# A product moved from GpSimd to VectorE in the main loop of a state-space, attention and expert layer

**Trace summary.** One profiled execution on the slowest core, in us unless ns is written; L12 is line 12 of the kernel. 1 busy time (PEld: TensorE's weight loads), 2 busy tenths in 40 slices (PEclk: granted clock), 3 DMA queues, 4 the chain that ended last, 5 costly groups with the idle time before them and its releaser, 6 DMA issues. The chain is left out here.

```text
span 1487.6 us, 19927 instructions
## 1 busy us (share of the span) xinstructions
PE 1191.8 (80%) x6200; PEld 385.5 (26%) x6201; DVE 1098.8 (74%) x1993; ACT 1052.8 (71%) x1355; POOL 429.3 (29%) x243
## 2 busy tenths in 40 slices
PE   3578399999999398988788988899888795844992
PEld 1333122222222011111111111111111113734991
DVE  6887499999999377787577877788777683861442
ACT  3667399999999299888788987888888791011230
POOL 0012200000000243454344544444553440117044
PEclk9889555555555599999899999999999997856996
DMA  5368821111111699999999999999999967302233
GB/s 159 118 224 284 265 79 43 37 35 37 43 44 22 164 255 229 240 228 224 247 218 240 233 245 247 227 236 224 242 235 225 214 170 195 111 2 80 67 92 99
DMA packets 109020, 244.53 MB, mean 164 GB/s; under 512 B 19744, under 2 KB 52064, under 8 KB 105568
## 3 DMA queue, kind: packets, MB, share of 16 engines
q1 hardware_dynamic: 101456, 236.62, 62.0%
q0 software_dynamic: 2048, 4.20, 1.0%
q10 hardware_dynamic: 5424, 2.56, 0.7%
HBM read 199.82 MB, written 43.52 MB: 164 GB/s over the span
## 5 line engine op out<-in xcount | busy, mean ns | idle before, releaser
L858 ACT ACTIVATE main_prob<-main_score 128x1024 f32<-128x1024 f32 x512 | 490.5, 1030 | 45.6 <-PE main_score L873 45.2
L836 POOL TENSOR_TENSOR main_state<-main_u,main_b_rows 128x1024 f32<-128x1024 f32 x128 | 311.4, 2433 | 391.8 <-DMA main_u<-u 391.7
L921 DVE TENSOR_TENSOR_SCAN main_state<-main_decay,main_state 128x1024 f32<-128x1024 f32 x128 | 292.3, 2284 | 154.6 <-POOL main_state L836 113.4
L873 PE MATMUL main_score<-q_stack,k_stack 96*128 96x512 bf16 x1024 | 301.7, 399 | 117.3 <-ACT main_prob L858 106.5
L661 ACT ACTIVATE max_over<-max_gap 128x512 f32<-128x512 f32 x512 | 305.3, 597 | 29.8 <-PE max_second L649 22.6
L648 PE MATMUL max_gap<-max_k_max,max_q_max 32*128 32x512 bf16 x512 | 296.6, 581 | 24.5 <-DMA max_k_max<-k_gap_parts 22.7
L669 DVE CUSTOM_DVE_ANT_0 max_over<-max_second,max_over 128x512 f32<-128x512 f32 x512 | 313.0, 686 | 4.3 <-ACT max_over L661 4.3
L649 PE MATMUL max_second<-max_k_max,max_q_max 32*128 32x512 bf16 x512 | 307.8, 602 | 0.0
L886 PE MATMUL main_head_out<-main_prob,main_v_cols 128*32 128x512 f32 x2048 | 283.0, 625 | 0.7 <-ACT main_prob L858 0.6
L928 DVE TENSOR_TENSOR main_state<-main_state,main_c_rows 128x1024 f32<-128x1024 f32 x128 | 213.7, 1670 | 3.3
L850 ACT ACTIVATE main_decay<-main_dt,a_rates 128x1024 f32<-128x1024 f32 x128 | 143.9, 1124 | 74.6 <-DVE main_state L921 51.1
(11 more groups left out here) (153 smaller groups left out, 932.9 us busy)
## 6 DMA issues: line engine op xcount, KB each, us to landing
main_dt<-dt SPq DMA_DIRECT2D x128, 512.0 KB, 11.2
main_u<-u SPq DMA_DIRECT2D x128, 512.0 KB, 11.2
k_stack<-k_parts SPq DMA_DIRECT2D x48, 192.0 KB
q_stack<-q_parts SPq DMA_DIRECT2D x16, 576.0 KB
max_q_max<-q_parts SPq DMA_DIRECT2D x32, 256.0 KB
zgate<-proj_zg SPq DMA_DIRECT2D x8, 512.0 KB, 4.5
xconv<-proj_xc SPq DMA_DIRECT2D x8, 512.0 KB, 5.1
dt<-proj_dt SPq DMA_DIRECT2D x8, 512.0 KB, 4.3
```

The lines of the kernel that those rows point to most:

```text
L836: pool.tensor_tensor(state[n % RING][:], u[n % SPREAD][:], b_rows[i // HALVES % 2][:], ALU.mult).then_inc(ub_done, 1)
L858: act.activation(prob[step % PROBS][:, x % 2 * 2:x % 2 * 2 + 2, :], score[x % 2][:], ACT.Exp, scale=SCALE).then_inc(exp_done, 1)
L873: mm = pe.matmul(score[x % 2][:, k, :], k_stack[g][:, h * SEQ + m * P:h * SEQ + (m + 1) * P], q_stack[g][:, h * SEQ + c * HALF:h * SEQ + ( ...
L921: dve.tensor_tensor_scan(h[:], decay[:], h[:], 0.0, ALU.mult, ALU.add).then_inc(scan_done, 1)
```

**Starting point.**

| what | value |
|---|---|
| median of three runs | 1495.64 us (1493.35 to 1496.06) |
| the profiled execution's own time | 1489.33 us |
| its span | 1487.6 us |
| VectorE busy over the span | 1098.8 us (74%) |
| ScalarE busy | 1052.8 us (71%) |
| TensorE busy | 1191.8 us (80%) |
| GpSimd busy | 429.3 us (29%) |
| stretch 820 to 920 us: VectorE, ScalarE, TensorE, GpSimd busy | 77.42, 85.26, 85.55, 46.05 us |
| the same stretch: DMA share, bytes moved, granted clock | 0.97, 243 GB/s, 0.95 |

**Computes.**

```python
def step(h, inp):
    dt_t, B_t, C_t, x_t = inp
    dA = jnp.exp(dt_t[:, :, None] * A[None])
    h = dA * h + (dt_t * x_t)[:, :, None] * B_t[:, None, :]
    y_t = jnp.sum(h * C_t[:, None, :], axis=-1)
    return (h, y_t)
...
attn = jnp.einsum('bhnd,bhmd->bhnm', q, k) * (1.0 / np.sqrt(DK))
attn = jax.nn.softmax(attn, axis=-1)
y = jnp.einsum('bhnm,bhmd->bhnd', attn, v)
```

**Modification.** The product of u and B for tile n + 1 is made by VectorE, in its order between the scan of tile n and the copy of sums or product with C that follow. GpSimd keeps the copies of v alone. The wait for the rows of B and C moves with the product; the semaphores that free the buffers are the same.

```diff
@@ gpsimd
-            for n in range(ALL_TILES):
-                i, at = n // TILES_I, n % TILES_I
-                if n == 0:
-                    spread_v(0, 0)
-                pool.wait_ge(u_loaded[n % SPREAD], 16 * (n // SPREAD + 1))
-                if n % (HALVES * TILES_I) == 0:
-                    pool.wait_ge(bc_loaded, 32 * (i // HALVES + 1))
-                if n >= RING:
-                    pool.wait_ge(pair_summed, (n - RING) // 2 + 1)
-                pool.tensor_tensor(state[n % RING][:], u[n % SPREAD][:], b_rows[i // HALVES % 2][:], ALU.mult).then_inc(ub_done, 1)
-                if at == 2:
-                    spread_v(i, 1)
-                if at == TILES_I // 2 + 4 and i + 1 < ITERS:
-                    spread_v(i + 1, 0)
+            for i in range(ITERS):
+                for g in range(SLOTS):
+                    spread_v(i, g)
@@ vector
+            def times_b(n):
+                i = n // TILES_I
+                dve.wait_ge(u_loaded[n % SPREAD], 16 * (n // SPREAD + 1))
+                if n % (HALVES * TILES_I) == 0:
+                    dve.wait_ge(bc_loaded, 32 * (i // HALVES + 1))
+                if n >= RING:
+                    dve.wait_ge(pair_summed, (n - RING) // 2 + 1)
+                dve.tensor_tensor(state[n % RING][:], u[n % SPREAD][:], b_rows[i // HALVES % 2][:], ALU.mult).then_inc(ub_done, 1)
+
             def times_c(n):
                 dve.wait_ge(scan_done, n + 1)
-                if n % (HALVES * TILES_I) == 0:
-                    dve.wait_ge(bc_loaded, 32 * (n // (HALVES * TILES_I) + 1))
                 h = state[n % RING]
                 dve.tensor_tensor(h[:], h[:], c_rows[n // (HALVES * TILES_I) % 2][:], ALU.mult).then_inc(hc_done, 1)
...
+            times_b(0)
             for n in range(ALL_TILES):
                 scan(n)
+                if n + 1 < ALL_TILES:
+                    times_b(n + 1)
                 if n % (TILES_I // PASSES) == 0 and n:
                     copy_sums(n // (TILES_I // PASSES) - 1)
                 times_c(n)
```

**Predicted.** The prediction took the queue of large loads, 5.6 us a tile, to bound the main loop, with ScalarE next at 5.24. About 8 us of ScalarE's waiting for the scan would come back, giving 1488 us, between 1468 and 1519.

**After the run.** New time over old: 1.0044, so close to no change.

The changed kernel takes 1498.49 us in the median of 20 runs, the kernel before 1489.80 us in 20 runs (the first three of them gave the 1495.64 us of the table). The ratio is 1.0044 with a 95% interval from 1.0023 to 1.0066: a small loss, clear of noise, where a gain was forecast. The profiled execution of the changed kernel has a span of 1499.2 us, 11.6 us more than that of before. Of these, 3.7 us lie ahead of the first scan, which starts at 518.2 us before and at 521.9 after, and 7.8 us between the first scan and the last, which starts at 1226.3 and at 1237.8.

What follows compares the result with a forecast made beforehand.

Steps and rivals of the forecast that it cites:

- the loads set the pace, and ScalarE comes next: Main loop: the queue of large loads takes about 5.6 us a tile, ScalarE's exponentials and decay 5.24 us.
- VectorE can carry the work: VectorE, main loop: 1.23 us added, so its sum per tile becomes 5.1 us against 4.4 before, under 5.24 and 5.6.
- contention with GpSimd: VectorE's product with C: median 1.23 us, mean 1.70, up to 3.4; the difference was laid to GpSimd and would go.
- u, product with B, product with C, scan: Path of a late u after the change: 4.7 us, against 4.6 before or up to 2 us more.
- the 8 us to be gained: ScalarE's 34.2 us of waiting for the scan: a quarter, about 8 us, was expected back.
- The way to a slower time that was named: VectorE's product with B, waiting for u, holds the product with C at 20 of 27 late tiles: 24 us, about 1520 us.

**Why the prediction was wrong.**

**The main cause.** The product with B was put between the scan and the copy of the attention sums, so an instruction that waits for a load stood ahead of a copy that TensorE needs. In seven places u was late just there, and TensorE stood still for 3.15 to 7.94 us each, 33.9 us in sum, since the PSUM bank of its sums was not yet emptied; in each it went on 0.1 us after the end of the copy. ScalarE, which needs TensorE's scores, waited 73.2 us for them over the main loop in place of 45.2, while its waits for the scan and for dt fell from 68.9 to 53.2: 12.3 us more in sum, where the profiled executions are 11.6 us apart. With the copy put ahead of the product in one tile of 16, where those places lie, the kernel took 1492.1 us; with all copies ahead 1488.5; with the product with B last 1488.1; as changed it took 1498.5, and before 1489.8. The order, not the engine, made the loss.

**Right: the loads set the pace, and ScalarE comes next.** The forecast let the queue of large loads set the pace of a tile and put ScalarE's work next. From 520 to 1220 us the DMA share is 0.96 before and 0.95 after. The three kernels with VectorE making the product and the copy ahead of it took as long as the one before (ratios 1.0003, 0.9995 and 0.9988, each with 1 in its interval). In the first of them, where the copy goes ahead in one tile of 16 and nothing else changes, ScalarE waited 31.2 us less for scores than in the changed kernel, of which 21.7 us came back as waits for dt and for the scan.

**Right: VectorE can carry the work.** The forecast had 5.1 us of work a tile on VectorE against 5.24 on ScalarE and a pace of 5.6. VectorE made 128 products of 1.2 us more, and the kernels with that load in another order lost nothing.

**Right: contention with GpSimd.** The forecast took the product with C's mean of 1.70 us against a median of 1.23 for contention with GpSimd, to go with the change. It went: all products with C take 1.215 to 1.222 us from 620 to 1220 us. Before, one that started 0.2 us after GpSimd's product took 3.21 us and ended 1.08 us after it. The Trainium skill, SBUF — State Buffer, section "SBUF: two separate sides", has a VectorE instruction with two SBUF inputs and a GpSimd instruction that reads SBUF share one port pair, which the one that starts first holds to its end. By that rule this product with C should stand still until GpSimd's is done and then run its 1.22 us, and the trace agrees within 0.14 us. The gain, about 0.45 us a tile, is not seen in the time: the kernels with the copy ahead have it and took as long as the one before.

**The step that failed.** The forecast followed the late u to the scan only, as "u, product with B, product with C, scan", and took the copies into account as part of 0.4 us of work a tile, not as something that can be held. The order in the diff has the copy behind the product with B in every fourth tile, and TensorE has one PSUM bank for the sums. The missing term was, from 620 to 1220 us, 26.6 us of added waiting for scores (38.2 to 64.8), against 14.8 us gained at the scan and 4.0 at dt.

**A second step that failed: the 8 us to be gained.** The forecast took the path of a late u to be shorter and expected a quarter of ScalarE's 34.2 us of waiting for the scan, from 620 to 1220 us, back as time. The wait fell, to 19.4 us in the changed kernel and to 23.4, 20.9 and 7.6 in the three with the copy ahead of the product. But in those three nothing of it came back as time that can be told (1492.1, 1488.5 and 1488.1 us against 1490.1 of the kernel before beside them), since ScalarE's wait for dt rose from 17.8 us to 32.2, 30.5 and 37.6. The forecast said itself that the loads set the pace, and put the wait for the next load at nothing. Its starting point was off too: 1488 us is 8 less than 1495.64, the median of three runs, and 20 runs of the same kernel have a median of 1489.8. That the kernels with the right order lie near 1488 is luck.

**The way to a slower time that was named had the wrong instruction.** The forecast's own way to a slower kernel, about 1520 us, was that the product with C, and with it TensorE's sums of two tiles' states, could be held behind the late u, at 24 us. With the product with C ahead of the product with B as well, the kernel was 0.4 us from the one with only the copies ahead. Holding the product with C behind the late u cost nothing that could be told. The instruction that mattered was the copy.

**What a hold costs.** In the changed kernel, 33.9 us of standing TensorE came to some 8 us of time. When the kernel before was given a longer hold of VectorE in one tile of 16, it took 1523.3 us with the copy behind the hold and 1512.7 with the copy ahead of it, against 1489.0. The 10.6 us between them are what the place of the copy adds, not the whole price of TensorE's 60.2 us of standing still: with the copy ahead ScalarE waited 73.6 us for the scan, with the copy behind only 33.0, and 103.0 instead of 48.2 for scores. What follows the time in both is the sum of ScalarE's waits for scores, the scan and dt over the main loop: 114.1 us before, 145.4 and 138.3 in the two, where the spans of the profiled executions are 29.8 and 25.9 us longer. With the product with B last it follows less closely: the sum is 8.5 us less than before, the span 1.8.

**What stays open.** The kernel before with only the wait for u ahead of that copy took 1494.4 us, 4.3 more than before, with a ratio of 1.0016 and an interval from 0.9993 to 1.0039. The wait alone was thus shown in the trace (25.4 us of TensorE) and not in the time; the longer hold shows it in both. How much of the loss is TensorE's lower clock after it stood still was not tried: of some 250 attention sums of eight matmuls, 13 took over 1.8 us in the changed kernel and 6 before. Why u is late at one place in 16 tiles was not tried.

**What to carry to other kernels.**

When work that waits for a load moves into an in-order engine, list everything that stands behind it until the next instruction that needs the load, and ask of each who waits for it. A short copy that empties a single buffer of TensorE goes ahead of such a wait; here it then waited 19.3 us for the sums in 31 places, and that cost nothing that can be measured. Where loads set the pace, expect that only a part of a wait won or made shows in the time: here 8 us for 34 us of standing TensorE. Add up all waits of the engine that comes next after the loads, not the one that the change was meant to shorten.

**What the runs showed of the hardware.**

A VectorE product of two 128x1024 f32 tiles took 1.20 to 1.23 us in the changed kernel, where GpSimd has no products, and up to 3.42 us beside a GpSimd product, which itself took 2.34 us at least and 3.37 at most. GpSimd's small copies of v (128x256 f32) changed their time with the order of VectorE's work: 1197 ns in the mean before, 628 ns in the changed kernel, 792 ns with the copy of sums ahead in one tile of 16, and 402 ns in both kernels in which all copies of sums stand ahead of the product with B. Why was not tried. After 3.15 to 7.94 us without work TensorE's eight matmuls of an attention sum took 1.93 to 1.94 us, against 1.06 us at full clock, in each of seven places, with a granted clock of 0.50 in the two us from their start.
